# Moving the last sample's normalisation from ScalarE and VectorE to GpSimd, and its first half ahead of the sample before it

## The chip, the cores and the metric

The kernel runs on one core of a Trainium2 chip. The metric is the device time of one execution in microseconds: the median of the runs of the kernel before is 346.81 us, of three runs between 346.81 and 347.04 us. The engines of the core run side by side, each through its own list of instructions in order: TensorE (PE in the profile, its weight loads PEld), VectorE (DVE), ScalarE (ACT), GpSimd (POOL), and SyncE (SP), which issues the DMAs here. They meet at semaphores.

## The reference, cut to what matters

The input is 8 samples of 512 tokens by 256 features. Every sample goes through a small adapter chosen by its profile, a layer norm with scale and shift, and then a quantised feed-forward network that is added to the input:

```python
z = relu(einsum('bsh,bhk->bsk', hidden, Wd) + bd)
y = hidden + einsum('bsk,bkh->bsh', z, Wu) + bu
mu = mean(y, -1); var = mean(square(y - mu), -1)
c = (y - mu) * rsqrt(var + EPS) * g + b
x = act_qdq(c)                       # scale = max(|c|) over ALL samples / 32767
up, gate = act_qdq(x @ Wup.T), act_qdq(x @ Wgate.T)
gate = act_qdq(gate * fixed_qdq_u16(sigmoid(gate)))
o = act_qdq(gate * up)
return input + o @ Wdown.T
```

What matters here is the first quantisation: its scale is one number, the largest magnitude of c over all eight samples. Nothing of the feed-forward network can start before the last sample's c is complete and has been reduced.

## The kernel before, in words

The first stage computes c, one sample after the other (t = 0 to 7; T = 8). For each sample TensorE makes z (`project_down`, line 1096) and y (`project_up`, line 1106); ScalarE applies the relu (line 508); VectorE adds the input and the bias that GpSimd has added to it (line 794), takes the statistics (lines 766 and 769) and prepares mean and variance (lines 772 and 773); GpSimd raises the variance to the power -0.5 (line 431) and multiplies it with the negated mean (line 434); ScalarE normalises four blocks of 256 columns, one instruction each, with the scale and shift of a token in a partition (`normalise`, line 533); TensorE turns the result by eight transposes, so that features lie on partitions (`transpose_y`, line 1117); ScalarE applies g and b while it copies the two chunks of 512 tokens out of PSUM banks 6 and 7 (`scale_c`, line 514); VectorE takes the largest magnitude (`take_cmax`, line 704, a helper that all absolute maxima share).

The order of the work around the end of this stage is written out by hand in each engine's list. Sample 7, the last, is cut into two halves of two blocks; `STAT_PARTS` has nine entries, two of them for this sample. Its transposed halves lie in other PSUM banks (`last_c`): the first in bank 3, the second in banks 4 and 5. In the kernel before:

- ScalarE runs `normalise(6)` (four blocks), `normalise(7)` (two blocks, sample 7's first half), `normalise(8, [2])` (the third block), then `scale_c(6)` (two instructions of 512), `scale_last(0)` (two of 256, line 523) and one chunk of `scale_last(1)`; then it copies the gate weights out of PSUM (line 581).
- VectorE adds and takes statistics of both halves (lines 806, 766 to 773), then `take_cmax(4)`, normalises the fourth block itself (`normalise_last`, line 779), `take_cmax(5)`, scales the other chunk of the second half out of PSUM (line 816), `take_cmax(6)`, and reduces the two halves of sample 7 (512 elements a partition each). The nine columns of maxima are then reduced to one (`global_max`, line 711).
- TensorE transposes the gate weights (`turn_weight`, line 1164), runs 8 products with the identity whose result is not used (`keep_clock(WARM[1])`, line 1085; the profile shows 16 instructions for 8), then `transpose_y(6)`, `transpose_last(0)` and `transpose_last(1)` (four transposes each, line 1128), waits for `scale_c(6)`, runs 8 more unused products, and spreads the maximum over the partitions (`spread_max`, line 1184).
- GpSimd has only the power and the product for each half (lines 431 and 434), and nothing after the second until the weights of the next products are to be quantised (line 419, at 73.88 us).

The semaphores: `rstd_ok` counts GpSimd's products, `yn_ok` ScalarE's normalised parts, `yn2_ok` VectorE's one block, `c_ps` finished groups of transposes, `c_sb` chunks that ScalarE scaled, `c2_sb` the one that VectorE scaled, `cmax_ok` reductions.

After the spread maximum VectorE rounds c, and TensorE starts the gate product (line 1198, from 60.54 us), which is followed by the up product and the rest.

Of the kernel before, what the change touches and what calls it, by code (L numbers as in the profile page):

```python
# [10 lines left out]
ALU = mybir.AluOpType  # L11
ACT = mybir.ActivationFunctionType
AX = mybir.AxisListType
# [11 lines left out]
def adaln_ffn_kernel(nc, x, x_turned, profile, down_w, down_b, up_w, up_b, ln_g, ln_b, w_gate, w_up, w_down, out):  # L25
    T, S, H = x.shape
    NPROF, _, K = down_w.shape
    I = w_gate.shape[0]
    Q = S // P
    HC, IC = H // P, I // P  # L30
# [45 lines left out]
    with ExitStack() as ctx:  # L76
# [318 lines left out]
        def _(pool):  # L395
# [7 lines left out]
            def add_bias(t):  # L403

                pool.wait_ge(x_in[t], 16)
                pool.wait_ge(bu_in[t], 16)
                if t >= 2:
                    pool.wait_ge(y_sb, t - 1)
                pool.tensor_tensor(xb[t % 2].rearrange("p (q h) -> p q h", q=Q),  # L409
                                   xs[t].rearrange("p (q h) -> p q h", q=Q),  # L410
                                   bu[t].rearrange("p (a h) -> p a h", a=1).to_broadcast([P, Q, H]),
                                   ALU.add).then_inc(xb_ok, 1)

            def quantise_weight(m):

                pool.wait_ge(wscale_ok, m + 1)
                wide, fine = (v.rearrange("p (n b) -> p n b", b=BLOCK) for v in (wnat[m], wdeq[m]))
                s, inv = (wscale[:, m, k, :].rearrange("p (n a) -> p n a", a=1).to_broadcast([P, NB, BLOCK]) for k in (0, 1))
                pool.tensor_tensor(fine, wide, inv, ALU.mult).then_inc(wint_ok, 1)
                pool.wait_ge(wint_ok, 3 * m - 2)  # L420
                pool.tensor_scalar(wdeq[m], wdeq[m], 1.0, INT_ROUND, ALU.mult, ALU.add).then_inc(wint_ok, 1)
                pool.wait_ge(wint_ok, 3 * m - 1)
                pool.tensor_scalar(wdeq[m], wdeq[m], -INT_ROUND, 1.0, ALU.add, ALU.mult).then_inc(wint_ok, 1)
                pool.wait_ge(wint_ok, 3 * m)
                pool.tensor_tensor(fine, fine, s, ALU.mult).then_inc(wdeq_ok, 1)
# [3 lines left out]
            for t, n, lo, hi in STAT_PARTS:  # L429
                pool.wait_ge(var_ok, n + 1)  # L430
                pool.tensor_tensor(rstd[:, t % 2, lo:hi], rstd[:, t % 2, lo:hi], half_neg[:, lo:hi], ALU.pow).then_inc(pow_ok, 1)
                pool.wait_ge(pow_ok, n + 1)

                pool.tensor_tensor(nmr[:, t % 2, lo:hi], nmean[:, t % 2, lo:hi], rstd[:, t % 2, lo:hi], ALU.mult).then_inc(rstd_ok, 1)  # L434
                if t + 2 < T:
                    add_bias(t + 2)
            quantise_weight(1)
            quantise_weight(2)

# [63 lines left out]
        def _(act):  # L503
# [5 lines left out]

            def scale_c(t):  # L510

                act.wait_ge(c_ps, t + 1)
                for c in range(HC):
                    act.activation(ubuf[:, TE * t + S * c:TE * t + S * (c + 1)], ps[:, CB + c, :], ACT.Identity,
                                   scale=pcols[:, 1 + c, t:t + 1], bias=pcols[:, 1 + HC + c, t:t + 1]).then_inc(c_sb, 1)

            def scale_last(half, chunks):

                t = T - 1
                act.wait_ge(c_ps, T + half)  # L520
                for c in chunks:
                    o = TE * t + S * c + HS * half
                    act.activation(ubuf[:, o:o + HS], last_c(half, c), ACT.Identity,
                                   scale=pcols[:, 1 + c, t:t + 1], bias=pcols[:, 1 + HC + c, t:t + 1]).then_inc(c_sb, 1)

            def normalise(n, blocks=None):

                t, _, lo, hi = STAT_PARTS[n]
                act.wait_ge(rstd_ok, n + 1)
                if t >= 2:  # L530
                    act.wait_ge(c_ps, t - 1)
                for q in blocks or range(lo, hi):
                    ins = act.activation(yn[t % 2][:, H * q:H * (q + 1)], ys[t % 2][:, H * q:H * (q + 1)], ACT.Identity,  # L533
                                         scale=rstd[:, t % 2, q:q + 1], bias=nmr[:, t % 2, q:q + 1])
                ins.then_inc(yn_ok, 1)
# [19 lines left out]
            relu_z(T - 1)  # L555
            scale_c(T - 3)
            normalise(T - 2)
            normalise(T - 1)
            normalise(T, [Q // 2])
            scale_c(T - 2)  # L560
            scale_last(0, range(HC))
            scale_last(1, range(1))

            def copy_weights(r):
# [129 lines left out]
        def _(dve):  # L694
# [8 lines left out]
            def reduce_abs(o, i, axes=AX.X):  # L703
                return dve.tensor_reduce(o, i, axes, ALU.max, apply_absolute_value=True)  # L704
# [67 lines left out]
                dve.tensor_scalar(nmean[:, s, lo:hi], mv[:, s, lo:hi, 0], -1.0, None, ALU.mult)  # L772
                dve.tensor_scalar(rstd[:, s, lo:hi], mv[:, s, lo:hi, 1], LN_EPS, None, ALU.add).then_inc(var_ok, 1)

            def normalise_last():
                s, q = (T - 1) % 2, Q - 1
                dve.wait_ge(rstd_ok, T + 1)
                dve.wait_ge(c_ps, T - 2)
                dve.tensor_scalar(yn[s][:, H * q:H * (q + 1)], ys[s][:, H * q:H * (q + 1)],
                                  mv[:, s, q, 0:1], rstd[:, s, q:q + 1], ALU.subtract, ALU.mult).then_inc(yn2_ok, 1)  # L780

            def take_cmax(t):
                dve.wait_ge(c_sb, HC * (t + 1))
                reduce_abs(mx[:, t:t + 1], ubuf[:, TE * t:TE * (t + 1)]).then_inc(cmax_ok, 1)
# [17 lines left out]
            for half in range(2):  # L802
# [5 lines left out]
                dve.wait_ge(y_sb, T + half)  # L808
                statistics(T - 1 + half)
            take_cmax(T - 4)  # L810
            normalise_last()
            take_cmax(T - 3)
            dve.wait_ge(c_ps, T + 1)
            o = TE * (T - 1) + S + HS
            dve.wait_ge(pcol_sb, 2)
            dve.tensor_scalar(ubuf[:, o:o + HS], last_c(1, 1), pcols[:, 2, T - 1:T], pcols[:, 2 + HC, T - 1:T], ALU.mult, ALU.add)\
                .then_inc(c2_sb, 1)
            take_cmax(T - 2)
            o = TE * (T - 1)
            dve.wait_ge(c_sb, HC * T)  # L820
            reduce_abs(mx[:, T - 1:T], ubuf[:, o:o + TE].rearrange("p (c n) -> p c n", c=HC)[:, :, 0:HS], AX.XY).then_inc(cmax_ok, 1)
            dve.wait_ge(c_sb, HC * T + 1)
            dve.wait_ge(c2_sb, 1)
            reduce_abs(mx[:, T:T + 1], ubuf[:, o:o + TE].rearrange("p (c n) -> p c n", c=HC)[:, :, HS:S], AX.XY).then_inc(cmax_ok, 1)
# [256 lines left out]
        def _(pe):  # L1081
            def keep_clock(n, bank=6):

                for k in range(n):
                    pe.matmul(ps[:, bank, 0:P], ident[:, :], ident[:, :], start=k == 0, stop=k == n - 1)  # L1085
# [32 lines left out]
                ins.then_inc(c_ps, 1)  # L1118

            def transpose_last(half):  # L1120
                pe.wait_ge(yn_ok, T + half)
                if half:
                    pe.wait_ge(yn2_ok, 1)
                    pe.wait_ge(y_sb, T + 1)
                for c in range(HC):
                    for q in range(2):
                        o = H * (2 * half + q) + P * c
                        ins = pe.transpose(last_c(half, c)[:, P * q:P * (q + 1)], yn[(T - 1) % 2][:, o:o + P], ident[:, :])
                ins.then_inc(c_ps, 1)
# [39 lines left out]
            turn_weight(0, 0, IC * HC, 0).then_inc(wT_ps, 1)  # L1169
            pe.wait_ge(c_sb, HC * (T - 2))  # L1170
            keep_clock(WARM[1])
            transpose_y(T - 2)
            transpose_last(0)
            transpose_last(1)
            pe.wait_ge(c_sb, HC * (T - 1))
            keep_clock(WARM[2])

            rounds = [0]
# [135 lines left out]
```

## Time and profile before

| | us |
|---|---|
| median of the runs (3) | 346.81 |
| lowest, highest | 346.81, 347.04 |
| the profiled execution's own time | 345.34 |
| its span in the profile | 343.5 |
| PE, DVE, ACT, POOL busy in the span | 307.6, 287.7, 183.7, 115.8 |

The span runs from the first to the last recorded instruction; the profiled execution's own time holds 1.84 us beside it. Starts are counted from the span's start. The row of a view begins with the start and the length in us; "x7" says that seven instructions of one kind are merged into one row, whose length goes from the first's start to the last's end. An engine can start an instruction before the one ahead of it has ended, so the distance of two starts (the pitch) can be shorter than the duration of one. In brackets stands the time that the engine had been idle, and who ended the wait. The whole span has 3047 instructions; what the change touches lies between 49 and 59 us.

### The profile page before, as it was taken

Reading aid. Unit: us, or ns where it says so; the run is one execution under the profiler, and the core shown is the slowest. Engines: PE = TensorE matmul, PEld = TensorE weight load, DVE = VectorE, ACT = ScalarE, POOL = GpSimd, SP = SyncE. Lnnn points to the kernel's source line nnn. Section 1 sums busy time; section 2 is a strip of 40 time slices with the busy share of each in tenths; the row PEclk is TensorE's granted clock in tenths of the full one; section 3 lists DMA queues with packets and bytes.
Section 4 is the critical chain, followed back from the end, with each engine's and each line's share of the span. In section 5 each row is a group of like instructions: output and inputs, shape, how many; then the busy total and the mean of one; then the engine's idle time right before and its main releaser. Section 6 shows DMA issues by size and latency. Waiting matters only on the chain.

```text
span 343.5 us, 3047 instructions
## 1 busy us (share of the span) xinstructions
PE 307.6 (90%) x924; PEld 158.9 (46%) x924; DVE 287.7 (84%) x351; ACT 183.7 (53%) x175; POOL 115.8 (34%) x72
## 2 busy tenths in 40 slices
PE   7989988999999999999999999960049999999996
PEld 6466667444444444444444444420048444444443
DVE  2967997999967664679999998999989997999943
ACT  1168867223232343249999997799894740313100
POOL 0577750039600000033307306999777000000000
PEclk9999999999999999999999999995559999999999
DMA  8999700000000000004214400026655005124112
GB/s 256 348 383 381 256 1 2 0 0 0 0 0 0 2 0 0 0 0 184 112 72 184 183 2 0 0 80 286 203 208 172 31 0 213 62 99 145 63 61 92
DMA packets 14029, 35.05 MB, mean 102 GB/s; under 512 B 1320, under 2 KB 7232, under 8 KB 13248
## 3 DMA queue, kind: packets, MB, share of 16 engines
q1 hardware_dynamic: 13088, 33.58, 26.6%
q10 hardware_dynamic: 928, 1.31, 1.2%
q8 instruction: 6, 0.10, 0.1%
q14 instruction: 7, 0.06, 0.1%
HBM read 24.40 MB, written 10.49 MB: 102 GB/s over the span
## 4 chain that ended last, share of the span: by engine, by line
PE 61%; DVE 18%; POOL 8%; issue 6%; ACT 5%; DMA 2%; ACTq 0%; DVEq 0%; POOLq 0%
PE ps L1198 42%; PE ps L1275 8%; POOL gbuf L470 7%; PE ps L1248 6%; DVE gint L953 3%; DVE wuT L953 3%; ACT gbuf L533 2%; PE ps L1106 2%; DVE gbuf L1024 2%; DMA ubuf<-in_L_ffn_w_gate 2%; DVE gbuf L1001 1%; DVE gbuf L766 1%; PE ps L1117 1%; ACT ps L658 1%; DVE gbuf L794 1%
## 5 line engine op out<-in xcount | busy, mean ns | idle before, releaser
L1198 PE MATMUL ps<-ubuf,gbuf 128*128 128x512 f32 (+1 forms) x192 | 83.1, 593 | 0.7 <-DVE ubuf L834 0.7
L1198 PE MATMUL ps<-ubuf,wuT 128*128 (+1 forms) x192 | 82.9, 592 | 0.0
L576 ACT ACTIVATE gbuf<-ps 128x1024 f32 (+1 forms) x24 | 24.6, 1024 | 61.2 <-PE ps L1198 61.2
L1198 PEld LDWEIGHTS ps<-ubuf,wuT 128*128 128x128 f32 x192 | 36.2, 190 | 45.1 <-issue 44.8
L1198 PEld LDWEIGHTS ps<-ubuf,gbuf 128*128 128x128 f32 x192 | 36.2, 190 | 44.9 <-issue 44.4
L704 DVE TENSOR_REDUCE mx<-gbuf (+1 forms) x24 | 28.7, 1213 | 20.1 <-ACT gbuf L576 20.1
L1085 PE MATMUL ps<-ident 128*128 128x128 f32 x140 | 21.6, 318 | 25.6 <-DVE mx L953 22.9
L704 DVE TENSOR_REDUCE mx<-ubuf 128x1 f32<-128x1024 f32 (+1 forms) x31 | 35.0, 1177 | 0.4 <-ACT ubuf L599 0.2
L1085 PEld LDWEIGHTS ps<-ident 128*128 128x128 f32 x140 | 20.3, 229 | 27.6 <-DVE mx L953 23.6
L470 POOL TENSOR_SCALAR gbuf<-gbuf,sc 128x3072 int16<-128x3072 f32 x8 | 22.6, 2825 | 17.8 <-DVE sc L724 17.0
L446 POOL TENSOR_SCALAR gint<-gbuf,sc 128x1536 int16<-128x1536 f32 (+1 forms) x3 | 5.9, 1972 | 65.1 <-DVE sc L724 59.0
L851 DVE TENSOR_REDUCE top<-gbuf (+1 forms) x8 | 26.7, 3343 | 0.0
L599 ACT ACTIVATE ubuf<-ps 128x1024 f32<-128x1024 f32 x24 | 23.1, 1010 | 2.7 <-PE ps L1198 2.7
L1024 DVE SCALAR_TENSOR_TENSOR gbuf<-ps,sc,gbuf 128x512 f32<-128x512 f32 (+1 forms) x23 | 16.4, 723 | 9.2 <-PE ps L1275 9.2
L409 POOL TENSOR_TENSOR gbuf<-gbuf 128x1024 f32<-128x1024 f32 x8 | 18.9, 2367 | 11.0 <-DMA gbuf<-in_L_cond_up_b 11.0
L1248 PE MATMUL ps<-ubuf,wdT 128*128 128x512 f32 (+1 forms) x52 | 20.8, 561 | 0.4 <-ACT ubuf L671 0.4
L1275 PE MATMUL ps<-gbuf 128*128 128x512 f32 (+1 forms) x48 | 19.0, 542 | 0.3 <-DVE gbuf L1024 0.3
L658 ACT ACTIVATE ps<-ubuf,sc 128x1536 int32<-128x1536 f32 x12 | 18.3, 1538 | 1.6 <-DVE mx L953 1.1
L483 POOL TENSOR_SCALAR ubuf<-ubuf,sc 128x3072 int16<-128x3072 f32 (+1 forms) x7 | 17.2, 2459 | 3.2 <-ACT ps L658 3.1
L1096 PE MATMUL ps<-ubuf,gbuf 128*128 128x512 f32 x32 | 17.0, 658 | 0.5 <-DMA gbuf<-in_L_cond_down_w 0.5
L533 ACT ACTIVATE gbuf<-gbuf,ubuf 128x256 f32<-128x256 f32 x31 | 16.0, 591 | 2.5 <-POOL ubuf L434 2.5
L1106 PE MATMUL ps<-gbuf 128*128 128x256 f32 x64 | 15.4, 383 | 2.2 <-ACT gbuf L508 1.4
(129 smaller groups left out, 471.1 us busy)
## 6 DMA issues: line engine op xcount, KB each, us to landing
up_spill<-ubuf SPq DMA_DIRECT2D x4, 1536.0 KB, 5.1
gbuf<-in_x SPq DMA_DIRECT2D x8, 512.0 KB, 8.0
ubuf<-in_x_turned SPq DMA_DIRECT2D x7, 512.0 KB, 8.4
ubuf<-up_spill SPq DMA_DIRECT2D x2, 1536.0 KB, 7.9
gbuf<-up_spill SPq DMA_DIRECT2D x4, 768.0 KB, 4.9
out<-gbuf SPq DMA_DIRECT2D x11, 256.0 KB, 2.0
gbuf<-in_x_turned SPq DMA_DIRECT2D x4, 512.0 KB, 4.2
gbuf<-in_x_turned SPq DMA_DIRECT2D x8, 256.0 KB, 3.4
```

The source lines that it names most:

```text
L470: pool.tensor_scalar(h16[:, 2 * TI * t:2 * TI * t + TI], gtile(t), col(K_H), -1.0, ALU.mult, ALU.mult)\
L533: ins = act.activation(yn[t % 2][:, H * q:H * (q + 1)], ys[t % 2][:, H * q:H * (q + 1)], ACT.Identity, scale=rstd[:, t % 2, q:q + 1], bias ...
L576: act.activation(gbuf[:, bass.ds(TI + TI * t + 2 * S * q, 2 * S)], ps[:, 2 * q:2 * q + 2, :], ACT.Copy).then_inc(pair_sb, 1)
L599: act.activation(ubuf[:, o:o + 2 * S], ps[:, 2 * q:2 * q + 2, :], ACT.Copy).then_inc(pair_sb, 1)
L704: return dve.tensor_reduce(o, i, axes, ALU.max, apply_absolute_value=True)
L851: dve.reduce_max(top[:, bass.ds(t, 1)], gtile(t), AX.X).then_inc(gtop_ok, 1)
L1024: dve.scalar_tensor_tensor(to[:, lo:hi], ps[:, source, lo:hi], col(S_O), x[:, lo:hi], ALU.mult, ALU.add)\
L1085: pe.matmul(ps[:, bank, 0:P], ident[:, :], ident[:, :], start=k == 0, stop=k == n - 1)
L1106: ins = pe.matmul(ps[:, YB + 2 * (t % 2) + q // 2, H * (q % 2):H * (q % 2 + 1)], zT[t % 2][:, P * q:P * (q + 1)], wu[t], start=True, stop= ...
L1198: ins = pe.matmul(ps[:, j, :], wT[:, I * c + P * j:I * c + P * (j + 1)], ubuf[:, bass.ds(TE * position + S * c, S)], start=c == 0, stop=c ...
L1248: ins = pe.matmul(ps[:, 2 * s + c, a:b], wdT[:, H * j + P * c:H * j + P * (c + 1)], oq32[s][:, S * j + a:S * j + b], start=j == a == 0, st ...
L1275: ins = pe.matmul(ps[:, bank, lo:hi], weights[name](i), operand(p, name)[:, S * i + lo:S * i + hi], start=fresh and i == 0, stop=i == IC / ...
```

## The change

GpSimd gets, behind the power and the product of each half of sample 7, two instructions that normalise the two blocks of that half, and counts each half in `yn2_ok`. ScalarE's and VectorE's normalisation of sample 7 goes. TensorE turns the first half of sample 7 ahead of sample 6; ScalarE scales it ahead of sample 6, and VectorE reduces it ahead of sample 6 and of its own chunk. The thresholds of `c_ps` and `c_sb` follow the new order, and the second row of unused products waits for the sixteenth chunk, which is again the second of `scale_c(6)`.

```diff
 # GpSimd, in the loop over STAT_PARTS, behind line 436
+                if t == T - 1:
+                    pool.wait_ge(rstd_ok, n + 1)
+                    pool.wait_ge(c_ps, T - 2)
+                    for q in range(lo, hi):
+                        ins = pool.tensor_scalar(yn[t % 2][:, H * q:H * (q + 1)], ys[t % 2][:, H * q:H * (q + 1)],
+                                                 rstd[:, t % 2, q:q + 1], nmr[:, t % 2, q:q + 1], ALU.mult, ALU.add)
+                    ins.then_inc(yn2_ok, 1)
 # ScalarE
-                act.wait_ge(c_ps, t + 1)                       # scale_c
+                act.wait_ge(c_ps, t + 1 + (t == T - 2))
-                act.wait_ge(c_ps, T + half)                    # scale_last
+                act.wait_ge(c_ps, T - 1 + 2 * half)
             normalise(T - 2)
-            normalise(T - 1)
-            normalise(T, [Q // 2])
+            scale_last(0, range(HC))
             scale_c(T - 2)
-            scale_last(0, range(HC))
             scale_last(1, range(1))
 # VectorE
             take_cmax(T - 4)
-            normalise_last()
             take_cmax(T - 3)
+            (wait c_sb >= HC*(T-1), reduce the first half of sample T-1 into mx[T-1])
             (wait c_ps >= T+1, scale the second half's second chunk, line 816)
-            take_cmax(T - 2)
-            (wait c_sb >= HC*T, reduce the first half of sample T-1)
+            (wait c_sb >= HC*T, reduce sample T-2 into mx[T-2])
             (wait c_sb >= HC*T + 1 and c2_sb, reduce the second half)
 # TensorE
-                pe.wait_ge(yn_ok, T + half)                    # transpose_last
+                pe.wait_ge(yn2_ok, half + 1)
                 if half:
-                    pe.wait_ge(yn2_ok, 1)
                     pe.wait_ge(y_sb, T + 1)
+            transpose_last(0)
             transpose_y(T - 2)
-            transpose_last(0)
             transpose_last(1)
-            pe.wait_ge(c_sb, HC * (T - 1))
+            pe.wait_ge(c_sb, HC * T)
             keep_clock(WARM[2])
```

Lines in brackets stand for unchanged or moved instructions in words.

## Rows read from the trace of the kernel before

**Rows 1.** Chain of waits, 43 to 62 us: start, us, engine, tile, line.

```profile
50.65 3.54 ACT gbuf L533 x7
54.19 1.34 ACT ubuf L514 x2
...
56.69 1.28 DVE mx L704 x2
...
57.99 0.17 DVE pm L711
...
58.21 0.50 PE ps L1184 x2
```

**Rows 2.** Timeline of ScalarE: start, us, engine, line, operation, count.

```profile
50.65 3.54 ACT L533 ACTIVATE gbuf<-gbuf,ubuf 128x256 f32<-128x256 f32 x7
54.09 1.43 ACT L514 ACTIVATE ubuf<-ps,ubuf 128x512 f32<-128x512 f32 x2
55.41 1.47 ACT L523 ACTIVATE ubuf<-ps,ubuf 128x256 f32<-128x256 f32 x3
...
55.41 0.56 ACT L523 ACTIVATE ubuf<-ps,ubuf 128x256 f32<-128x256 f32 x1
```

**Rows 3.** Timeline of VectorE from 52 to 58 us.

```profile
52.49 0.41 DVE L779 TENSOR_SCALAR gbuf<-gbuf,ubuf 128x256 f32<-128x256 f32 x1
52.82 1.21 DVE L704 TENSOR_REDUCE mx<-ubuf 128x1 f32<-128x1024 f32 x1
54.94 0.54 DVE L816 TENSOR_SCALAR ubuf<-ps,ubuf 128x256 f32<-128x256 f32 x1 [0.91 <-PE ps L1128]
...
55.55 1.22 DVE L704 TENSOR_REDUCE mx<-ubuf 128x1 f32<-128x1024 f32 x1
...
56.69 1.27 DVE L704 TENSOR_REDUCE mx<-ubuf 128x1 f32<-128x512 f32 x2
```

**Rows 4.** Timeline of TensorE from 50 to 58 us.

```profile
50.81 2.05 PE L1085 MATMUL ps<-ident 128*128 128x128 f32 x16 [0.23 <-ACT ubuf L514]
52.77 1.09 PE L1117 MATMUL ps<-ident,gbuf 128*128 128x128 f32 x8
53.75 1.15 PE L1128 MATMUL ps<-ident,gbuf 128*128 128x128 f32 x8
55.57 2.05 PE L1085 MATMUL ps<-ident 128*128 128x128 f32 x16 [0.67 <-ACT ubuf L514]
...
52.77 0.66 PE L1117 MATMUL ps<-ident,gbuf 128*128 128x128 f32 x4
```

**Rows 5.** Timeline of GpSimd from 49 to 53 us.

```profile
49.62 0.70 POOL L431 TENSOR_TENSOR ubuf<-ubuf 128x2 f32<-128x2 f32 x1 [0.66 <-DVE ubuf L773]
...
51.49 0.70 POOL L431 TENSOR_TENSOR ubuf<-ubuf 128x2 f32<-128x2 f32 x1 [0.90 <-DVE ubuf L773]
52.26 0.20 POOL L434 TENSOR_TENSOR ubuf<-ubuf 128x2 f32<-128x2 f32 x1
```

**Rows 6.** GpSimd's groups by line and shape: count, busy us, mean ns of one.

```profile
L446 POOL TENSOR_SCALAR gint<-gbuf,sc 128x1536 int16<-128x1536 f32 x2 | 3.1, 1546 | 59.0 <-DVE sc L724 59.0
L446 POOL TENSOR_SCALAR gint<-gbuf,sc 128x3072 int16<-128x3072 f32 x1 | 2.8, 2825 | 6.1 <-DVE mx L897 6.1
...
L495 POOL TENSOR_TENSOR gbuf<-wdT 128x384 f32<-128x384 f32 x1 | 1.0, 995 | 0.0
```

**Rows 7.** Timeline of VectorE and GpSimd, 73 to 77 us.

```profile
73.13 0.19 DVE L744 TENSOR_SCALAR gbuf<-gbuf 128x48 f32<-128x48 f32 x1
75.45 1.25 DVE L744 TENSOR_SCALAR gbuf<-gbuf 128x48 f32<-128x48 f32 x1
...
73.88 2.78 POOL L419 TENSOR_TENSOR ubuf<-ubuf,gbuf 128x1536 f32<-128x1536 f32 x1 [21.43 <-DVE gbuf L745]
```

**Rows 8.** Stretches with their granted clock (PEclk), then TensorE's timeline there.

```profile
10.00:20.00 10.00, 8.64 (x36) 5.73 (x35) 8.37 (x14) 1.93 (x4) 6.39 (x5) 1.00 1.05 386
250.00:255.00 5.00, 1.64 (x7) 1.64 (x8) 4.68 (x5) 4.96 (x4) 4.07 (x2) 0.50 0.53 221
...
17.75 1.97 PE L1106 MATMUL ps<-gbuf 128*128 128x256 f32 x8 [0.93 <-ACT gbuf L508]
...
253.36 9.23 PE L1085 MATMUL ps<-ident 128*128 128x128 f32 x60 [22.90 <-DVE mx L953]
```

More of the change, by code:

```diff
@@ L773, in statistics @@
                 dve.tensor_scalar(rstd[:, s, lo:hi], mv[:, s, lo:hi, 1], LN_EPS, None, ALU.add).then_inc(var_ok, 1)
[L775 to L780, printed above, removed]
             def take_cmax(t):
@@ L810, in _ @@
             take_cmax(T - 4)
-            normalise_last()
             take_cmax(T - 3)
+            o = TE * (T - 1)
+            dve.wait_ge(c_sb, HC * (T - 1))
+            reduce_abs(mx[:, T - 1:T], ubuf[:, o:o + TE].rearrange("p (c n) -> p c n", c=HC)[:, :, 0:HS], AX.XY).then_inc(cmax_ok, 1)
             dve.wait_ge(c_ps, T + 1)
@@ L817, in _ @@
                 .then_inc(c2_sb, 1)
-            take_cmax(T - 2)
+            dve.wait_ge(c_sb, HC * T)
+            reduce_abs(mx[:, T - 2:T - 1], ubuf[:, TE * (T - 2):TE * (T - 1)]).then_inc(cmax_ok, 1)
             o = TE * (T - 1)
-            dve.wait_ge(c_sb, HC * T)
-            reduce_abs(mx[:, T - 1:T], ubuf[:, o:o + TE].rearrange("p (c n) -> p c n", c=HC)[:, :, 0:HS], AX.XY).then_inc(cmax_ok, 1)
             dve.wait_ge(c_sb, HC * T + 1)
```

## The prediction

> **What bounds the kernel now.** I read the chain of waits first, because it says which engine's work sets the moment at which the feed-forward part can start. Around the change it goes through ScalarE without a gap: seven normalising blocks from 50.65 us, then the two chunks of sample 6; then VectorE's last reductions, the maximum of maxima at 57.99, and TensorE's spread at 58.21 [rows 1]. Everything behind depends on that one number, so each microsecond won or lost before 57.99 moves the whole rest by the same amount, and nothing else of the change can move the end. The timelines of the engines then say why ScalarE is the one. Seven blocks take 3.54 us, a pitch of 0.51, and three of them are sample 7's; sample 6's chunks start at 54.09, when the blocks are done [rows 2]. TensorE is nearly as late: unused products keep it until 52.77, and sample 6 is turned from 52.77 to 53.86 [rows 4]. So the reader is to see two queues that both end near 54: taking work off ScalarE frees at most the time until the next one, TensorE, is late.
>
> **GpSimd's new work.** The trace has no 256-column tensor_scalar on GpSimd. The same operation with one scalar from memory takes 1.546 us on 1536 columns and 2.825 on 3072 [rows 6]: 0.833 ns a column and 0.27 fixed, so 0.48 for 256. The bounds: in proportion alone 1.546 x 256 / 1536 = 0.26; above, a two-input operation on 384 columns takes 1.00 [rows 6], whole. I take 0.48, the row of the same operation, and call it p.
>
> First half: the power starts at 49.62 [rows 5]. In the second half power and product together end 52.26 + 0.20 - 51.49 = 0.97 behind the power's start [rows 5], so the first half's product ends at 50.59; with the 0.07 between power and product (52.26 less 52.19) as the price of the added wait on its own product, the blocks run from 50.66 to 50.66 + 2p = 51.62. The other added wait, on the transposes of sample 5, costs nothing: sample 5's chunks had followed those transposes before ScalarE's blocks started at 50.65. Queued behind the blocks on GpSimd is only the second half's power, which started at 51.49 [rows 5]: it is pushed to 51.65. Its product ends at 52.62, its blocks run from 52.69 to 53.65.
>
> **TensorE.** It stays with its unused products until 52.77 [rows 4], as the wait ahead of them is unchanged. Sample 7's first half has then been ready for 1.15 us. The pitch of a transpose is (53.75 - 52.77) / 8 = 0.1225, and four of them end 0.66 behind their start [rows 4]: first half 52.77 to 53.43, sample 6 from 53.26 to 53.26 + 1.09 = 54.35, second half from 54.24 (its blocks were ready at 53.65, slack 0.59) to 54.90. The three groups are as long together as before; only their order differs, and the last ends where it did.
>
> **ScalarE.** Three blocks go, 3 x 0.51 = 1.5 us. Four remain and end near 52.7, and here most of the gain is lost: the first half's transposes end only at 53.43. The three scaling instructions of 256 take 1.47 in all and 0.56 each, so a pitch of (1.47 - 0.56) / 2 = 0.45 [rows 2]. With 0.04 for the hand-over (the one from TensorE to VectorE: 53.75 + 1.15 to 54.94, rows 3 and 4) the first half runs from 53.47; its second instruction ends at 54.48 and the engine is free at 54.37. Sample 6 then starts at 54.39, set by TensorE, and ends 1.43 later [rows 2] at 55.82. Before it ended at 54.09 + 1.43 = 55.52: its end comes 0.30 *later*, because a half sample now stands ahead of it. The chunk of the second half follows at 55.7 and ends near 56.3, before it is needed.
>
> **VectorE.** The normalised block goes; it delayed the next reduction by 52.82 - 52.49 = 0.33 [rows 3], in time that VectorE then spent waiting (0.91 ahead of line 816, rows 3), so it is worth nothing. What does count is the tail. Before, one reduction of 1024 (pitch 56.69 - 55.55 = 1.14) and two of 512 (together 1.27) followed sample 6's end. Now one reduction of 512 stands in front: it starts at 54.48 + 0.03 = 54.51, takes some 0.63 (half of 1.27), line 816 follows from 55.14 to 55.68, and VectorE is waiting when sample 6 is complete. From 55.85 it needs 1.14 + 0.64 + 0.03 = 1.81: the maximum of maxima starts at 57.66 instead of 57.99. The 0.63 of the moved reduction, less the 0.30 by which sample 6 is later, is 0.33 won.
>
> **What is late next.** The unused products in front of the spread wait for sample 6 too. They start 0.05 behind its end (55.57 against 55.52, rows 2 and 4), now at 55.87, and take 2.05 [rows 4], so they end at 57.92. The spread could start at 57.66 + 0.22 (58.21 - 57.99, rows 1) = 57.88. The two meet; if the products end last the gain is 0.29 instead of 0.33. I take 0.3.
>
> **The sum.** The profiled execution took 345.34 us; 345.34 - 0.3 = 345.0. The median of the runs, 346.81, lies 1.47 above that execution. The edit touches nothing that would change this distance, so for the runs I subtract the same 0.3: 346.81 - 0.3 = **346.5 us**. A change of under 0.2% (0.69 us) can't be told from none; this gain is 0.09%.
>
> **Rivals.**
>
> *Nothing is gained.* The slack of VectorE in front of sample 6 is 55.85 - 55.68 = 0.17, of the spread 0.04 the wrong way. Where line 816 comes 0.3 later than worked out, or sample 6's scaling does, the shorter tail is used up: 346.8. For it: three margins under 0.2. Against it: each of the durations stands in a row of the same stretch.
>
> *GpSimd is late: slower.* Place: the second half. Its blocks are ready at 51.73 + 4p, since the first half's two blocks hold up the power as well. TensorE then ends the transposes 0.66 later, and line 816 starts at 52.43 + 4p, *ahead* of sample 6's reduction in VectorE's list, which therefore waits with it. From its start the maximum of maxima is 0.54 + 0.03 + 1.81 = 2.38 away. It decides from line 816 starting at 55.28, p = 0.71; at p = 0.80 the gain is gone; at the upper bound p = 1.00 the maximum starts at 56.43 + 2.38 = 58.81, 0.82 later than before: 346.81 + 0.82 = 347.6. For it: two scalars from memory, of which no row shows the price. Against it: rows of the same operation scale with columns to 0.48.
>
> A second wait can join in: VectorE's 48-column tensor_scalar took 0.19 beside an idle GpSimd, and 1.25 from 75.45 on, until 76.70; GpSimd's 2.78 us operation ended at 73.88 + 2.78 = 76.66 [rows 7]. Lines 772 and 773 are such instructions and end just ahead of the second power, inside the first half's blocks (50.66 to 51.62). Held until 51.62 they would delay the power by some 0.3, to about 51.95, and the second half to 53.95: still inside the slack of 0.59, so nothing at p = 0.48, but the point from which lateness counts falls to p of about 0.64. The Trainium skill (SBUF — State Buffer, "Who interferes with whom") says that whichever of the two engines starts first holds the shared ports for the whole instruction and the other stands fully blocked, and names VectorE's tensor_scalar among those concerned; the trace agrees, with 1.25 against 0.19 us.
>
> *The clock falls.* TensorE's idle time ahead of the second row of unused products grows from 0.67 [rows 4] to 55.87 - 54.90 = 0.97. A fall would show as a granted clock of 0.50 (1.2 GHz), as after 22.90 us of idle time at 253.36 [rows 8]; in that stretch seven products took 1.64, 0.234 each, against 2.05 / 16 = 0.128 [rows 4], so sixteen would take 1.7 more: 346.81 - 0.3 + 1.7 = 348.2. Against it: 0.93 of idle time at 16.8 us stands inside a stretch granted 1.00, 2.4 GHz [rows 8].
>
> *The change gives ScalarE's whole 1.5 us.* This would need sample 6 turned before 53; unused products hold TensorE until 52.77 in the same order. It would give 345.3.
>
> **Chances.** Forecast 0.62, nothing gained 0.20, GpSimd late 0.09 (two in three of them beyond 0.69 us), clock 0.03, whole 1.5 us 0.06. Faster by over 0.2%: 0.06 and 0.03 of the forecast's upper end, 0.09. Slower: 0.06 + 0.03 and 0.02 for other executions, 0.11. The rest, 0.80, is within 0.2%. The forecast's own range is 346.2 to 346.8; the runs themselves lie 0.23 apart and the profiled execution 1.47 below them, so the range reaches to half of that below, 345.7, and above to where p is 0.95, 347.4.
>
> **What would show it.** Right: four blocks at line 533 instead of seven from 50.65; GpSimd's new instructions near 0.48, the second pair done by 54.2; line 1128 ahead of line 1117 at 52.77; line 514 for sample 6 from 54.4; ScalarE idle some 0.7 ahead of it; one reduction of 512 ahead of line 816; the maximum of maxima near 57.7 and line 1198 starting near 60.2 instead of 60.54. Wrong: GpSimd's new instructions above 0.7, line 816 waiting beyond 55.3, a granted clock under 1.00 between 55 and 60, or a start of line 1198 within 0.1 of 60.54.

## The result, and the profile after

The first comparison ran each kernel 22 times: the changed one took 344.82 us in the median (344.37 to 346.55), the one before 346.88 (345.21 to 347.79), a ratio of 0.9965 with a 95% interval of 0.9948 to 0.9981. That is 0.35% faster, 1.2 us by the ratio. The forecast was 346.5 us in a range of 345.7 to 347.4: the direction is right, the time lies outside the range, and the gain is four times the forecast 0.3.

The list of single executions says more than the medians. Both kernels fall into two groups with nothing between them (345.89 to 346.52 is empty for the kernel before, 344.92 to 346.12 for the changed one). In four sets of executions of the kernel before and two of the changed one:

| | lower group: number, median | upper group: number, median |
|---|---|---|
| before | 62, 345.3 | 48, 347.05 |
| changed | 21, 344.64 | 13, 346.24 |

Fourteen more executions of the kernel before, in e2 and h1 below, divide into 6 and 8 at the same two places. Group against group the change is worth 0.66 and 0.81 us. The rest of the 1.2 us, and of the 2.06 us between the first two medians, is the share of the groups: in that comparison 8 of 22 executions of the kernel before were in the lower group and 14 of 22 of the changed one. In the next set 20 of 31 executions of the kernel before were, and its median fell to 345.54 with not a line edited.

The profile of the changed kernel is of an execution of 346.44 us, the upper group; both profiles of before that are compared with it here are of the lower one. So its span, 344.7 us, is *longer* than the 343.5 of before, and the starts of the two traces must be aligned at a place ahead of the change: the last up projection of the first stage (line 1106 before, 1105 after), at 46.43 us before and at 48.15 after. TensorE's timeline of the changed kernel, the rows that answer to [rows 4]:

```profile
48.15 1.97 PE L1105 MATMUL ps<-gbuf 128*128 128x256 f32 x8 [0.82 <-issue]
...
52.53 2.05 PE L1084 MATMUL ps<-ident 128*128 128x128 f32 x16 [0.23 <-ACT ubuf L521]
54.42 0.60 PE L1126 MATMUL ps<-ident,gbuf 128*128 128x128 f32 x4
54.85 1.04 PE L1116 MATMUL ps<-ident,gbuf 128*128 128x128 f32 x8
55.73 0.64 PE L1126 MATMUL ps<-ident,gbuf 128*128 128x128 f32 x4
57.47 2.05 PE L1084 MATMUL ps<-ident 128*128 128x128 f32 x16 [1.10 <-ACT ubuf L521]
59.51 0.49 PE L1182 MATMUL ps<-ident,pm 128*128 128x128 f32 x2
```

Its ScalarE, answering to [rows 2]:

```profile
52.37 2.07 ACT L540 ACTIVATE gbuf<-gbuf,ubuf 128x256 f32<-128x256 f32 x4
55.06 1.02 ACT L530 ACTIVATE ubuf<-ps,ubuf 128x256 f32<-128x256 f32 x2 [0.62 <-PE ps L1126]
55.97 1.45 ACT L521 ACTIVATE ubuf<-ps,ubuf 128x512 f32<-128x512 f32 x2
```

VectorE, answering to [rows 3]:

```profile
56.11 0.69 DVE L709 TENSOR_REDUCE mx<-ubuf 128x1 f32<-128x512 f32 x1 [0.72 <-ACT ubuf L530]
56.72 0.54 DVE L816 TENSOR_SCALAR ubuf<-ps,ubuf 128x256 f32<-128x256 f32 x1
57.45 1.81 DVE L709 TENSOR_REDUCE mx<-ubuf 128x1 f32<-128x1024 f32 x2 [0.20 <-ACT ubuf L521]
59.30 0.16 DVE L716 TENSOR_REDUCE pm<-mx 128x1 f32<-128x9 f32 x1
```

GpSimd, answering to [rows 5]:

```profile
51.34 0.70 POOL L431 TENSOR_TENSOR ubuf<-ubuf 128x2 f32<-128x2 f32 x1 [0.75 <-DVE ubuf L778]
52.12 0.20 POOL L434 TENSOR_TENSOR ubuf<-ubuf 128x2 f32<-128x2 f32 x1
52.42 1.09 POOL L441 TENSOR_SCALAR gbuf<-gbuf,ubuf 128x256 f32<-128x256 f32 x2
53.48 0.70 POOL L431 TENSOR_TENSOR ubuf<-ubuf 128x2 f32<-128x2 f32 x1
54.25 0.20 POOL L434 TENSOR_TENSOR ubuf<-ubuf 128x2 f32<-128x2 f32 x1
54.55 1.10 POOL L441 TENSOR_SCALAR gbuf<-gbuf,ubuf 128x256 f32<-128x256 f32 x2
```

What to see: four blocks on ScalarE instead of seven; the two half-groups of line 1126 around sample 6's line 1116; one reduction of 512 ahead of line 816 and one of 1024 and one of 512 behind sample 6; GpSimd's two pairs. Measured from the last up projection, in us:

| | before | forecast | changed |
|---|---|---|---|
| sample 6's scaling starts | 7.66 | 7.96 | 7.82 |
| maximum of maxima starts | 11.56 | 11.23 | 11.15 |
| first gate product starts | 14.11 | 13.78 to 13.82 | 13.69 |

Where the other group comes from shows 25 us earlier. TensorE's timeline of the changed kernel there (start, busy us, line, tiles; in brackets the idle time ahead and what ended it), and behind it the view of stretches of 2 us (length, then busy us and count of PE, PEld, DVE, ACT and POOL, granted clock, DMA share, GB/s):

```profile
17.70 1.88 PE L1095 MATMUL ps<-ubuf,gbuf 128*128 128x512 f32 x4
21.91 1.90 PE L1116 MATMUL ps<-ident,gbuf 128*128 128x128 f32 x8 [2.33 <-ACT gbuf L540]
23.60 2.78 PE L1105 MATMUL ps<-gbuf 128*128 128x256 f32 x8
```

```profile
20.00:22.00 2.00, 0.09 (x1) 0.12 (x2) 1.97 (x9) 2.00 (x5) 1.95 (x1) 0.99 1.04 386
22.00:24.00 2.00, 2.00 (x9) 1.94 (x10) 0.05 (x1) 0.49 (x2) 1.79 (x3) 0.50 1.08 383
24.00:26.00 2.00, 2.00 (x7) 1.62 (x6) 0.00 (x0) 2.00 (x4) 1.74 (x1) 0.65 1.04 385
```

TensorE idled 2.33 us ahead of the first transposes, the granted clock (the third figure from the end) fell to 0.50, 1.2 GHz, and the eight transposes took 1.90 us and the next projection 2.78, against 1.06 to 1.09 and 1.89 to 1.97 elsewhere. That is 1.7 us, in a place that the change doesn't touch; the groups' medians lie 1.75 us apart for the kernel before and 1.60 for the changed one.

### The profile page after: what moved, and what is told of

It reads as the page before. It is cut to its first block, busy times and chain, and to the rows that moved or that the text cites. A ratio compares the mean times of both kernels' runs of the same rounds, so it can differ in the third digit from the quotient of the medians.

```text
span 344.7 us, 3046 instructions
## 1 busy us (share of the span) xinstructions
PE 306.1 (89%) x924; PEld 158.8 (46%) x924; DVE 285.9 (83%) x350; ACT 182.4 (53%) x172; POOL 119.5 (35%) x76
## 4 chain that ended last, share of the span: by engine, by line
PE 63%; DVE 15%; POOL 8%; issue 6%; ACT 4%; DMA 2%; SPq 1%; DVEq 0%; POOLq 0%; ACTq 0%
PE ps L1196 42%; PE ps L1273 8%; POOL gbuf L477 7%; PE ps L1246 6%; DVE gint L952 3%; DVE wuT L952 3%; PE ps L1105 2%; DMA gbuf<-in_L_cond_up_b 2%; DVE gbuf L1023 2%; DVE gbuf L1000 1%; PE ps L1116 1%; DVE gbuf L792 1%; ACT gbuf L540 1%; DVE gbuf L771 1%; PE ps L1084 1%
## 5 line engine op out<-in xcount | busy, mean ns | idle before, releaser
L581 ACT ACTIVATE gbuf<-ps 128x1024 f32 (+1 forms) x24 | 24.6, 1024 | 61.4 <-PE ps L1196 61.4
L1084 PE MATMUL ps<-ident 128*128 128x128 f32 x140 | 20.7, 309 | 25.9 <-DVE mx L952 22.9
L1084 PEld LDWEIGHTS ps<-ident 128*128 128x128 f32 x140 | 19.4, 221 | 27.5 <-DVE mx L952 23.5
L409 POOL TENSOR_TENSOR gbuf<-gbuf 128x1024 f32<-128x1024 f32 x8 | 20.3, 2547 | 9.5 <-DMA gbuf<-in_L_cond_up_b 9.5
L1105 PE MATMUL ps<-gbuf 128*128 128x256 f32 x64 | 16.3, 400 | 2.2 <-ACT gbuf L515 1.4
L540 ACT ACTIVATE gbuf<-gbuf,ubuf 128x256 f32<-128x256 f32 x28 | 14.5, 591 | 4.8 <-POOL ubuf L434 4.8
L1095 PE MATMUL ps<-ubuf,gbuf 128*128 128x512 f32 x32 | 15.2, 598 | 1.2 <-DMA gbuf<-in_L_cond_down_w 1.2
```

Of the source, the lines that this page charges most:

```text
L581: act.activation(gbuf[:, bass.ds(TI + TI * t + 2 * S * q, 2 * S)], ps[:, 2 * q:2 * q + 2, :], ACT.Copy).then_inc(pair_sb, 1)
L1105: ins = pe.matmul(ps[:, YB + 2 * (t % 2) + q // 2, H * (q % 2):H * (q % 2 + 1)], zT[t % 2][:, P * q:P * (q + 1)], wu[t], start=True, stop= ...
```

## The experiments

Three numbers are read from each profile, since single medians still move by some tenths with the first 46 us (the last up projection starts between 45.95 and 48.15 us): from the last up projection to the first gate product (*near*), from there to the first product of line 1248 or its counterpart (*far*, the end of the last global maximum), and the median of the executions. Where two medians stand in a row, they are those of the lower and the upper group; the medians of e1 and e2 mix the groups.

| | near | far | median | profile's own time |
|---|---|---|---|---|
| before | 14.11 | 204.60 | 345.3 / 347.05 | 345.34 |
| changed | 13.69 | 204.40 | 344.64 / 346.24 | 346.44 |
| e1 changed again | 13.69 | 204.39 | 344.74 | 344.40 |
| e2 before again | 14.11 | 204.60 | 346.72 | 345.24 |
| e3 changed + 4 products | 13.69 | 204.39 | 344.55 | 344.50 |
| e4 before + 4 products | 14.11 | 204.59 | 345.18 | 345.19 |
| f1 e3 + 3 activations | 13.68 | 204.30 | 344.84 | 344.80 |
| g1 e3 + 5 activations | 13.68 | 204.61 | 345.07 | 344.72 |
| f2 e3, shorter row | 13.34 | 204.84 | 344.42 | 345.66 |
| f3 e3, GpSimd only | 13.93 | 204.36 | 345.11 | 344.55 |
| f4 e3, GpSimd twice | 15.25 | 204.40 | 346.14 | 346.22 |
| g2 e4, order only | 14.80 | 204.60 | 346.31 | 345.80 |
| g3 f1 and f2 together | 13.34 | 204.33 | 344.31 | 344.07 |
| h1 before, third profile | 14.10 | 204.62 | one execution | 344.88 |

The medians of e, f and g come from different sets, and from set to set they carry no tenths: f1 lies 0.29 above e3 and g1 0.52, although *near* and *far* together differ by -0.10 and 0.21. f3's 345.11 against the 344.7 expected is of this size too, while its *near* is 13.93 for the 13.86 expected. What the differences of the first 46 us come from is not shown.

**e1 and e2: both kernels again.** Nothing edited.

> The changed kernel once more, nothing edited, for a second profile and more executions. Theory A (two forms of the start): single executions fall into two groups 1.5 to 1.7 us apart, near 344.7 and 346.3 us, whichever kernel it is; in the upper group TensorE idles 2.3 us ahead of the first transposes (about 20 to 22 us) and its granted clock falls to 0.50 there, in the lower group it doesn't. The share of the groups is chance, so the ratio to the kernel before moves with it from call to call (0.9950 to 1.000), while lower group against lower group stays 0.6 to 0.8 us faster. Theory B (all of the 1.2 us is the change's own): no groups that line up with the clock at 20 to 25 us, ratio 0.9965 again.

> The kernel before once more, nothing edited, as a kernel of its own: what two sets of executions of one and the same program differ by. Theory A: ratio anywhere from 0.996 to 1.004 by the share of the two groups (near 345.3 and 347.0 us), the groups themselves at the same two places in both sets. Theory B: ratio 1.000 within 0.1%, no groups.

Measured: e1 has 7 executions from 344.35 to 344.79 and 5 from 346.12 to 346.32, ratio 0.9978 (0.9958 to 0.9999); e2 has 5 from 345.24 to 345.34 and 7 from 346.63 to 348.02, ratio 1.0008 (0.9986 to 1.0031). The groups are there whichever kernel runs, as Theory A said, and the ratio of the changed kernel moved with their shares. One thing of it fell: e1's profile is of the lower group, and TensorE idles there too, as e1's timeline of TensorE and its stretch behind it show.

```profile
21.55 1.06 PE L1116 MATMUL ps<-ident,gbuf 128*128 128x128 f32 x8 [2.06 <-ACT gbuf L540]
```

```profile
22.00:24.00 2.00, 2.00 (x14) 1.82 (x13) 0.00 (x0) 1.34 (x3) 1.92 (x3) 1.00 1.06 375
```

After 2.06 us of idle time the clock stayed at 1.00 (2.4 GHz) and the transposes took 1.06; after 2.33 it fell. Idle time near 2 us alone is not the sign of the upper group; the fall is.

**e3 and e4: the gap filled.** In both kernels:

```diff
                 if t == 2:
                     pe.wait_ge(pcol_sb, 2)
+                    keep_clock(4)
```

> The changed kernel with four more unused products (8 instructions, about 1.0 us) in TensorE's list right ahead of the first transposes of sample 0, where the upper group idles 2.3 us. Theory A: the idle time falls to 1.3 us, the granted clock stays at 1.00 between 20 and 26 us, and the upper group vanishes: all executions between 344.5 and 345.4 us (the lower group is delayed by up to 0.5 us, since its idle time there is only 0.44). Theory B: two groups as before or everything 0.5 to 1.0 us later, the distance of groups unchanged.

> The kernel before with the same four unused products. Theory A: one group, between 345.1 and 346.0 us, and against the changed kernel with the same products a clean difference of the change's own 0.5 to 0.8 us (my forecast had 0.3). Theory B: the difference to it is 1.2 us, as between the medians of the two kernels without them.

Measured: e3 344.31 to 344.96 in 8 executions, e4 344.96 to 345.52 in 12; the upper group is gone in both. Both sets begin 0.1 to 0.2 below what was expected: the delay of the lower group was reckoned from an idle time of 0.44, and e1 has 2.06. e3's TensorE:

```profile
17.66 1.88 PE L1095 MATMUL ps<-ubuf,gbuf 128*128 128x512 f32 x4
19.38 1.05 PE L1084 MATMUL ps<-ident 128*128 128x128 f32 x8
21.62 1.09 PE L1116 MATMUL ps<-ident,gbuf 128*128 128x128 f32 x8 [1.19 <-ACT gbuf L540]
```

The idle time ahead of the transposes is 1.19 us. Theory B is out: the groups lie in the start, not in the change. And the pair gives the change's own worth with no shares in it: 344.55 against 345.18, 0.63 us, a ratio of 0.9982 (resampling the executions gives 0.9974 to 0.9989). That is 0.18%: real, and half of what the first ratio showed. Against the 0.3 of the forecast it is still double. The table says where it is: 0.42 near the change, 0.20 far behind it.

**f1 and g1: the far 0.2 us.** The chain of waits of e2 and e1 behind 240 us has the same rows, but for a pause in ScalarE's issue. ScalarE's timeline there, e2 (before) first, then e1 (changed):

```profile
245.80 1.54 ACT L658 ACTIVATE ps<-ubuf,sc 128x1536 int32<-128x1536 f32 x1 [0.61 <-DVE mx L953]
```

```profile
244.90 1.54 ACT L663 ACTIVATE ps<-ubuf,sc 128x1536 int32<-128x1536 f32 x1 [0.31 <-DVE mx L952]
```

Both are the ninth instruction of their line, the first half of the fifth sample (the expectations call it the fifth Abs), and the first that also waits for a reload from memory; the one of before starts 0.30 later behind what releases it. Put into e3:

```diff
+            for k in range(3):          # f1; range(5) in g1
+                act.activation(sc[:, 28 + k:29 + k], half_neg[:, 0:1], ACT.Copy)
```

> The changed kernel with the four unused products at the start (as in e3), and three activations of one column each on ScalarE, behind the copies of the gate weights, where ScalarE then idles 6 us; their outputs are not used. They give ScalarE's list back the three instructions that the change took out. Theory C (ScalarE's list): the 0.2 us by which the kernel gets shorter behind 60 us comes from a stall of 0.30 us in ScalarE's issue, which stood on the chain of waits at 245.5 us before and no longer does because three instructions fewer lie ahead of it. Then here the stall is back (0.61 us of idle time ahead of the fifth Abs instead of 0.31), from the first gate product to the end of the span takes 283.0 us again instead of 282.8, the stretch before stays as it is (13.69 us from the last up projection to the first gate product), and the time is 344.75 us. Theory D (the 0.2 is something else, such as the reload from memory): 282.8, no stall there, 344.55 us.

Measured, ScalarE's timeline of f1:

```profile
245.37 1.54 ACT L665 ACTIVATE ps<-ubuf,sc 128x1536 int32<-128x1536 f32 x1 [0.31 <-DVE mx L954]
```

Far is 204.30. The count of three was wrong: the stall did not come back, and far became 0.09 shorter still. The next expectation speaks of 0.34 us of the stall one step later in the changed kernel. e1's chain has them as one piece at 248.38; f1's has 0.07, 0.02 and 0.20 at the same step, so the difference is 0.05 and not 0.34.

> f1 with five small activations on ScalarE instead of three. Three did not bring the stall back to 245 us, and in that run it is at no place of the chain at all, while the changed kernel has 0.34 us of it one step later, at 248.5 us. Theory C2 (ScalarE's issue stalls once at a fixed place of its list): the change took out not three but five instructions, three activations and the two waits of their own that stand ahead of them; with five back, the stall is where it was in the kernel before: 0.61 us of idle time ahead of the fifth Abs instead of 0.31, and 283.0 us from the first gate product to the end instead of 282.8 (changed) or 282.7 (three). Theory G (the stall has to do with the time of day of the transfers, not with the list): 282.7 to 282.8, 0.31 us. The stretch before it stays at 13.69 us either way.

Measured, ScalarE's timeline of g1:

```profile
245.28 1.54 ACT L665 ACTIVATE ps<-ubuf,sc 128x1536 int32<-128x1536 f32 x1 [0.61 <-DVE mx L954]
```

The stall is back at the same instruction, 0.61, and far is 204.61 as before the change, with near untouched at 13.68. So the pause of 0.30 us ahead of this Abs stands in every profile whose list has the old length ahead of it (before, e2, e4, g2, h1 and g1: idle time 0.60 or 0.61, far 204.59 to 204.62) and in none with a list five or two shorter (0.31). It is worth 0.22 us of far against e3. The next two Abs take 3.06 us together in the lists that are five shorter and 2.99 in all others, which is most of f1's 0.09. The 0.2 us has nothing to do with normalising: ScalarE's list alone, five instructions shorter or not, takes it off or puts it back. What makes the pause is not shown.

**f2: TensorE's row of unused products.** e3 with

```diff
-    WARM = (10, 8, 8, 5, 7)
+    WARM = (10, 4, 8, 5, 7)
```

> e3 with 4 unused products instead of 8 between the transposes of the gate weights and those of sample 7's first half. Theory E (as forecast: after the change it is TensorE's unused products, not GpSimd, that hold up the first half): the first half is turned as soon as GpSimd has it, some 0.9 us earlier, its scaling starts when ScalarE ends its four blocks, 0.6 earlier, sample 6's chunks end 0.4 earlier, and the first gate product starts 0.4 us earlier: 13.3 us instead of 13.69 behind the last up projection, 344.15 us. Theory F (GpSimd or ScalarE bounds it): no change, 344.55 us. If the granted clock suffers from the shorter row, slower than 344.55.

Measured: near 13.34, 0.35 less, so Theory E. TensorE and ScalarE of f2:

```profile
51.65 1.16 PE L1084 MATMUL ps<-ident 128*128 128x128 f32 x8 [0.23 <-ACT ubuf L521]
52.69 0.66 PE L1126 MATMUL ps<-ident,gbuf 128*128 128x128 f32 x4
53.61 1.09 PE L1116 MATMUL ps<-ident,gbuf 128*128 128x128 f32 x8 [0.26 <-ACT gbuf L540]
```

```profile
53.46 1.00 ACT L530 ACTIVATE ubuf<-ps,ubuf 128x256 f32<-128x256 f32 x2
54.74 1.45 ACT L521 ACTIVATE ubuf<-ps,ubuf 128x512 f32<-128x512 f32 x2 [0.28 <-PE ps L1116]
```

The first half is turned at once, ScalarE goes from its four blocks into the scaling without a pause (0.62 us of idle time before), and sample 6's transposes now wait for its fourth block. Nine of its ten executions took 343.99 to 344.75; the tenth, 345.66, is the profiled one. There the clock, low since TensorE's long pause behind 230 us, came back later: 0.50 in the stretch from 256 to 258 us and 0.67 in the next, against 0.95 and 1.00 in e3, so that the unused products (253.16 to 263.28) hold up the spread, whose maximum is ready at 262.52: far 204.84. This is 0.45 of the 1.16 us by which this execution lies above e3's profile; 1.05 lies ahead of the last up projection (47.27 against 46.22 us), and 0.35 is gained near the change.

**f3 and g2: each half of the change alone.** f3 is e3 with sample 6 ahead again (`scale_c(T - 2)` before `scale_last(0)`, `transpose_y(T - 2)` before `transpose_last(0)`, the old order of VectorE's reductions); g2 is e4 with the new order, and `normalise(T - 1)`, `normalise(T, [Q // 2])` and `normalise_last()` where they were.

> e3 with GpSimd's blocks, but the old order: sample 6 is turned, scaled and reduced ahead of sample 7's first half. By the forecast's way of reckoning: sample 6 is turned where it was (ScalarE's fourth block and the unused products end at the same time), its scaling starts right then instead of behind three more blocks and ends 0.25 us earlier, and the tail stays at one reduction of 1024 and two of 512: 13.86 us from the last up projection to the first gate product (14.11 before the change, 13.69 with all of it), 344.7 us. A rival: the removed blocks alone carry the gain, 13.69 and 344.55 us; another: they carry nothing without the order, 14.11 and 345.0 us.

> The kernel before, with the four unused products at the start (as in e4), and the new order alone: sample 7's first half is turned, scaled and reduced ahead of sample 6, but ScalarE and VectorE normalise it as before. By the forecast's way of reckoning: the first half is not normalised until ScalarE's sixth block, 0.5 us before the seventh ends; its transposes and scaling then stand ahead of sample 6's, whose chunks end 1.2 us later; the shorter tail gives 0.6 back: 14.7 us from the last up projection to the first gate product against 14.11, 345.8 us. A rival (the order alone gives what VectorE's tail saves): 13.8 us or less, 344.9 us.

Measured: f3 13.93, g2 14.80. GpSimd's blocks alone give 0.18 of the 0.42; the order alone costs 0.69. Together they give more than GpSimd's blocks alone because the order pays only when the first half is ready early: in g2 TensorE waits 0.89 us for ScalarE's blocks before it can turn it, and 13.8, the rival, is far off. TensorE's timeline of g2:

```profile
53.48 0.66 PE L1130 MATMUL ps<-ident,gbuf 128*128 128x128 f32 x4 [0.89 <-ACT gbuf L533]
```

**f4: GpSimd's blocks done twice.** e3 with

```diff
+                    for q in range(lo, hi):
+                        pool.tensor_scalar(xb[0][:, H * q:H * (q + 1)], ...)   # same input and scalars
                     for q in range(lo, hi):
                         ins = pool.tensor_scalar(yn[t % 2][:, H * q:H * (q + 1)], ...)
```

> e3 with GpSimd's blocks of each half done twice (the first time into a buffer that is not used), so that a half costs it some 2.2 us instead of 1.1: the forecast's rival of a late GpSimd, made on purpose. Reckoned as there: the first half is late by 0.2 us, the second half's power waits for it, line 816 comes 3.0 us behind where it was, ahead of sample 6's reduction in VectorE's list, and the first gate product starts 1.6 us later: 15.3 us instead of 13.69, 346.2 us. A rival: the slack takes it (the second half's blocks are needed 0.6 us after they end), under 0.5 us lost, 345.0 us or less.

Measured: 15.25, 1.56 lost; median 346.14. The forecast's rival works as reckoned: TensorE waits for GpSimd's second half, and line 819, the former 816, holds up sample 6's reduction. TensorE's timeline of f4, and VectorE's:

```profile
56.06 0.66 PE L1129 MATMUL ps<-ident,gbuf 128*128 128x128 f32 x4 [1.69 <-POOL gbuf L444]
```

```profile
56.75 0.54 DVE L819 TENSOR_SCALAR ubuf<-ps,ubuf 128x256 f32<-128x256 f32 x1 [1.48 <-PE ps L1129]
57.21 1.80 DVE L712 TENSOR_REDUCE mx<-ubuf 128x1 f32<-128x1024 f32 x2
```

**g3: what the experiments point to.** f1 and f2 together, nothing else.

> f2 and f1 together: the changed kernel, four unused products ahead of the first transposes, four instead of eight behind the gate weights' transposes, three small activations on ScalarE. If what f1 and f2 showed adds up: 13.34 us from the last up projection to the first gate product (as f2), 282.7 us from there to the end (as f1, where the clock rises as early as there), 344.1 us in the median, below the changed kernel and the one before. If f2's later rise of the clock (half speed until 259 us instead of 256) belongs to its edit, 283.2 and 344.6 us.

Measured: near 13.34, far 204.33, nine executions from 343.99 to 344.52 with a median of 344.31, a ratio to the kernel before of 0.9950 (0.9932 to 0.9969). It beats the kernel before; its median lies 0.24 us below e3's, which is of another set, while near and far of the two profiles differ by 0.35 and 0.06. No execution is in an upper group. The clock's later return of f2 is not seen in its profile, whose own time is 344.07.

**h1: the kernel before, a third profile.**

> The kernel before, nothing edited, for one more profile: both of its profiles so far are of the lower group. If this one is near 347 us, Theory A wants TensorE idle for over 2 us ahead of the first transposes (about 20 to 22 us), a granted clock of 0.50 behind that, and 14.11 and 283.0 us in the two stretches behind; if it is near 345.3 us, an idle time there under 1 us and a granted clock of 1.00.

Measured: 344.88 us, the lower group, with 1.92 us of idle time ahead of the first transposes and a clock of 1.00. The idle time that I had tied to the group is wrong here as in e1. The first profile of before, of the lower group too, has another start; its TensorE:

```profile
7.27 3.75 PE L1096 MATMUL ps<-ubuf,gbuf 128*128 128x512 f32 x4 [0.47 <-DMA gbuf<-in_L_cond_down_w]
21.86 1.06 PE L1117 MATMUL ps<-ident,gbuf 128*128 128x128 f32 x8 [0.44 <-ACT gbuf L533]
```

Its first projection took 3.75 us, against 1.95 in h1; TensorE was through with the projections ahead of the transposes 2.0 us later than in h1, and the gap was 0.44 instead of 1.92 (e2: 3.75 and 0.25). So the lower group holds executions with a long gap and with a short one. Why that projection took twice as long is open; the granted clock reads 1.00 there. No profile of the kernel before in its upper group exists, so that its clock falls there is concluded from e4, where the filled gap removes the group, and was not seen.

## Why the prediction was wrong, step by step

*The frame failed, and with it the time.* "The edit touches nothing that would change this distance": the 1.47 us between the profiled execution and the median was taken for a fixed distance. It was the distance of the two groups. 345.34 is one of the lower group, 346.81 to 347.04 are three of the upper. The rows for the doubt were there: a profiled execution 0.4% below three runs that agree within 0.1%. From the sum 345.0 for the lower group and 346.5 for the upper would have followed, and a median at either, by chance of the majority. The lower bound of 345.7 lay above the whole lower group (344.35 to 344.92). Had most of the changed kernel's executions been in the upper group, the median would have lain inside the range, by luck. The second miss is of size: where no group can enter, the gain is 0.63 us (e3 against e4), twice the 0.3.

*"Nothing else of the change can move the end" failed as well.* 0.20 us were won far behind, because a pause of ScalarE's issue went away (g1 puts it back). The timeline of before shows the 0.61 us ahead of that Abs; the forecast put everything behind 57.99 at nothing.

*The sum near the change was right in mechanism and short in size:* 0.42 for 0.33 (taken as 0.3). Its terms:

- GpSimd's p was taken as 0.48; it is 0.556 (pitch 0.54), and the wait on its own product 0.10 instead of 0.07. The second half's blocks are done 0.08 ahead of their transposes (54.55 + 1.10 against 55.73), not 0.59: p is closer to its edge than I said. f4 shows what lies behind the edge: 2.2 us a half and 1.56 us lost.
- "It stays with its unused products until 52.77" was misread. At 52.77 sample 6's transposes had waited for ScalarE's fourth block too; when they no longer stand first (after), the transposes start 1.89 behind the row's start instead of 1.96, and when they do (f3) it is 1.96 again. Four of them end 0.60 behind their start instead of 0.66, for which I have no cause. So the first half's scaling starts 0.13 earlier than worked out. Sample 6's scaling follows it without idle time, at 55.06 + 0.91 = 55.97: ScalarE's own two instructions set it, 0.04 behind what TensorE (54.85 + 1.04 and 0.04 for the hand-over) would allow, where the forecast had TensorE set it. It starts 0.14 earlier than worked out, 0.16 later than before instead of 0.30.
- VectorE's tail is 59.30 - 57.45 = 1.85 instead of 1.81, 0.04 the other way. 0.33 + 0.14 - 0.04 is 0.43, measured 0.41 at the maximum of maxima (sample 6's scaling took 1.45 instead of 1.43).
- Two slips of the working change nothing: 3.54 over seven blocks is not their pitch, which is (3.54 - 0.59) / 6 = 0.49, and 346.5 less half of 1.47 is 345.8.
- "The two meet" held: the products end at 57.47 + 2.05 = 59.52 and the spread starts at 59.51, while the maximum ends at 59.46.

*The rivals.* GpSimd late did not happen, and its reckoning was right when it was made to (15.25 for 15.3). The clock did not fall between 55 and 60: after 1.10 us of idle time TensorE ran its unused products in the same 2.05. Nothing gained and the whole 1.5 us: neither.

The wait that was reckoned beside the late GpSimd, until the end of the first half's pair of blocks, did not occur. VectorE's lines 777 and 778 of the changed kernel fall into that pair (52.42 to 53.51) and take 0.17 and 0.18, against 0.17 and 0.16 at 51.02 and 51.10 in the same trace:

```profile
52.89 0.17 DVE L777 TENSOR_SCALAR ubuf<-ubuf 128x2 f32<-128x2 f32 x1
52.97 0.18 DVE L778 TENSOR_SCALAR ubuf<-ubuf 128x2 f32<-128x2 f32 x1
```

The same line on 4 columns took 0.83 at 21.14 us in this trace, beside the two-input operation on GpSimd from 19.61 to 21.96, as [rows 7] had 1.25. The rule of the Trainium skill that was cited (SBUF — State Buffer, "Who interferes with whom") says that the later of the two engines stands fully blocked for the earlier one's instruction, where VectorE's tensor_scalar runs in a two-port mode. These rows neither bear it out nor contradict it for GpSimd's tensor_scalar: the first of the pair ends at 52.97 and the second starts at 52.96, just where the two VectorE instructions stand, and e1 and f4 have the same position.

## What to carry to other kernels

Look at the single executions before the median: a profiled time that lies clearly off runs which agree among themselves was the sign here that the program has two forms, and then a few tenths can only be forecast, or measured, form against form, or after the gap that divides them is filled. When work is taken off the engine that ends a stage, work out what the next engine was waiting for at its first instruction behind that work, since a row that starts right behind another need not have been held by it. And an edit moves every later instruction of the engines it shortens: a stall of 0.3 us in another stage can come onto the chain, or off it.

## What the runs showed of the hardware

- The clock fell behind 2.33 us of idle time in one execution of the changed kernel and stayed behind 2.06 in another; the fall cost 1.7 us. With about 1 us of unused products in that gap none of 79 executions of eight kernels lies in an upper group, and the granted clock from 22 to 26 us is 1.00 in the profile of each, and in f2's, the ninth kernel with this edit. The Trainium skill (TensorE: Matmul & The Clock Gate, "Part 1") says that the number of products at the low clock varies from run to run of one kernel; the traces agree, with the first 20 products of the changed kernel taking 4.03 us in its first profile and 4.64 in e1. The granted clock reads 1.00 there in both, so this is read from the pace: 4.64 / 20 is 0.232 each, as the 0.234 at a clock of 0.50 [rows 8].
- ScalarE's issue pauses for 0.30 us ahead of one instruction, and whether it does depends on the length of the list ahead: five instructions fewer and the pause is gone, three of the five put back and it stays away, all five and it is back (0.61, 0.31, 0.31, 0.61 us of idle time in before, changed, f1, g1). The Trainium skill (Runtime: NRT & Kernel Launch, "Instruction fetch mechanics") says that an engine's instructions are brought in by blocks of a fixed number, in order. A pause at a block's edge could look like this; that it is one, no run here shows.
- A tensor_scalar of 256 columns with two scalars from memory took GpSimd 0.556 us.
